# Node sums as nine fp32 rows, four banks and deeper steps between passes, and another order of sums and scores in the GAT passes

## The edit

The weights of the edges, and with them the sums of the weights at the nodes, are kept as nine fp32 rows (eight heads and the maximum's row) in place of three bf16 parts of nine rows each; the two operations of VectorE and the one of ScalarE that made the lower parts are gone, and the matmul that sums the weights takes the fp32 one-hot rows. The nine rows are turned to node rows by a transpose in place of a matmul with a constant matrix that also added the three parts. Four PSUM banks in place of two take the transposed sums between passes, and two in place of three the tables; the steps of `to_next` lie two batches further apart, and the ring of normalised rows holds 24 blocks in place of 8. In the two GAT passes all four quarters of the group before are summed and added ahead of the scores of the current group; in the other softmax passes the order stays.

```diff
-ZR = 27
+ZR = 9
...
+HN = {GAT1: 8, GCN: 24, GATV2: 24, ATTN: 24}
...
-        wm = sb("weights_and_max", [P, 2, GT, ZR], BF16)
-        wrest = sb("weights_rest", [P, P])
+        wm = sb("weights_and_max", [P, 2, GT, ZR])
...
-        b_acc, b_turn, b_table = (b_oht, b_feat), (b_keys, b_small), (b_sum0, b_sum1, b_e)
+        b_acc, b_turn, b_table = (b_oht, b_feat, b_keys, b_small), (b_sum0, b_w), (b_sum1, b_e)
...
@@ TensorE: table
-                        if some(t - 2):
-                            pe.wait_ge(tab_made.sem, tab_made.at(q, t - 2))
+                        if some(t - 1):
+                            pe.wait_ge(tab_made.sem, tab_made.at(q, t - 1))
...
@@ TensorE: aggregate
-                            pe.wait_ge(wm_low.sem, wm_low.at(q, gr.g + 1))
+                            pe.wait_ge(wm_made.sem, wm_made.at(q, gr.g + 1))
...
-                            last = mm(sums_of(path, u, j, ZR)[1], wm[:, gr.par, k, :], oh[:, gr.par * GT + k, 0:W],
+                            last = mm(sums_of(path, u, j, ZR)[1], wm[:, gr.par, k, :], oh_wide[:, u % 2, j * P:j * P + W],
...
@@ TensorE: body of a softmax pass
+                        early = q in (GAT1, GAT2)
+                        if before is not None and early:
+                            aggregate(before, 2)
+                            aggregate(before, 3)
                         turn_scores(gr)
                         turn_ends(gr)
-                        if before is not None:
+                        if before is not None and not early:
                             aggregate(before, 2)
                         turn_carry(gr)
-                        if before is not None:
+                        if before is not None and not early:
                             aggregate(before, 3)
                         turn_weights(gr)
...
@@ TensorE: turn_node_sums
-                        last = mm(b_w[:, 9 * i:9 * i + 9], node_columns(zacc, i), cst[0:ZR, C_S9:C_S9 + 9], start=True,
-                                  stop=True)
+                        last = tr(b_w[:, ZR * i:ZR * (i + 1)], node_columns(zacc, i), ident[0:ZR, 0:ZR])
...
@@ TensorE: turn_sums (turn_normed and loop_features in the same way)
-                    if some(b - 1):
+                    if some(b - 3):
                         read = out_made if q in (GAT1, GATV2, ATTN) else res_added
-                        pe.wait_ge(read.sem, read.at(q, b - 1))
+                        pe.wait_ge(read.sem, read.at(q, b - 3))
...
@@ TensorE: to_next (VectorE and ScalarE in the same way)
-                    for b in range(NB + 4):
+                    for b in range(NB + 6):
                         if b < NB:
                             residual(q, b)
-                        if b >= 4:
-                            table(nxt, b - 4)
-                        if 3 <= b < NB + 3:
-                            turn_hidden(nxt, b - 3)
+                        if b >= 6:
+                            table(nxt, b - 6)
+                        if 5 <= b < NB + 5:
+                            turn_hidden(nxt, b - 5)
...
@@ ScalarE: body of a softmax pass
                         func(wm[:, gr.par, :, 0:8], p_wm[gr.par].rearrange("p (h k) -> p k h", k=GT),
-                             ACT.Copy).then_inc(wm_hi.sem, 1)
+                             ACT.Copy).then_inc(wm_made.sem, 1)
...
-                        act.wait_ge(wm_rest.sem, wm_rest.at(q, gr.g + 1))
-                        func(wm[:, gr.par, :, 9:17], wrest[:, :].rearrange("p (h k) -> p k h", k=GT),
-                             ACT.Copy).then_inc(wm_mid.sem, 1)
...
@@ VectorE: softmax pass
-                    def split_rest(gr):
...
-                    def split_low(gr):
...
+                    def finish_before(before, starts):
+                        accumulate(before, 0, starts)
+                        for u in (2, 3):
+                            messages(before, u)
+                            accumulate(before, u - 1, starts)
+                        accumulate(before, 3, starts)
...
                         starts = windows(before) if before is not None else None
+                        early = q in (GAT1, GAT2)
+                        if before is not None and early:
+                            finish_before(before, starts)
                         if q in (GAT1, GAT2):
                             scores(gr)
...
-                        if before is not None:
+                        if before is not None and not early:
                             accumulate(before, 0, starts)
                         carry(gr)
-                        if before is not None:
+                        if before is not None and not early:
                             messages(before, 2)
                             accumulate(before, 1, starts)
                         rows(gr)
-                        if before is not None:
+                        if before is not None and not early:
                             messages(before, 3)
                             accumulate(before, 2, starts)
                         weigh(gr)
-                        if before is not None:
+                        if before is not None and not early:
                             accumulate(before, 3, starts)
-                        split_rest(gr)
-                        split_low(gr)
```

More of the change, by code:

```diff
@@ L71 @@
 VOFF = {GAT1: 0, GAT2: 0, GCN: 0, GATV2: 0, ATTN: 128}
-C_ID, C_IOTA, C_HM4, C_HX4, C_HX8, C_HZ, C_S9, C_DB, C_END = (
-    0, 128, 256, 260, 388, 516, 543, 552, 553)
+C_ID, C_IOTA, C_HM4, C_HX4, C_HX8, C_HZ, C_DB, C_END = (
+    0, 128, 256, 260, 388, 516, 525, 526)
 (V_AS1, V_AD1, V_B1, V_AS2, V_AD2, V_B2, V_BL, V_BR, V_ATT, V_BO, V_GW, V_GB, V_GM) = range(13)
@@ L222, in build @@
         node_c = sb("node_coefficients", [P, 2, NI, 8])
-        hn = oh_mem[:, 0:8 * P].rearrange("p (a b) -> p a b", b=P)
+        hn = oh_mem[:, :].rearrange("p (a b) -> p a b", b=P)
         oh_flat = oh_mem[:, :].bitcast(I32)
@@ L360, in build @@
         oh_widened = signal("one_hot_widened", per_group(4))
[L361 to L364, removed]
+        wm_made = signal("weights_and_max_made", per_group(1))
         pens_made = signal("row_pens_by_head_made", per_group(2))
@@ L672, in _ @@
             for n, w in ((0, W_1T), (1, W_2T)):
-                mm(b_w[:, 8 * n:8 * n + 8], wt(w), gat_cols[:, n, :], start=True, stop=True).then_inc(gat_mm, 1)
+                mm(b_e[:, 8 * n:8 * n + 8], wt(w), gat_cols[:, n, :], start=True, stop=True).then_inc(gat_mm, 1)
             def turn_hidden(q, b):
@@ L680, in turn_hidden @@
                 for j, i in enumerate(batch(b)):
-                    last = tr(b_turn[b % 2][:, j * P:(j + 1) * P], hn[:, i % 8, :], ident)
+                    last = tr(b_turn[b % 2][:, j * P:(j + 1) * P], hn[:, i % HN[q], :], ident)
                 last.then_inc(hn_turned.sem, 1)
@@ L696, in table @@
                     for t in parts_of(q, b):
-                        if some(t - 2):
-                            pe.wait_ge(tab_made.sem, tab_made.at(q, t - 2))
+                        if some(t - 1):
+                            pe.wait_ge(tab_made.sem, tab_made.at(q, t - 1))
                         for j, i in enumerate(part(q, t)):
-                            last = mm(b_table[t % 3][:, j * TF[q]:(j + 1) * TF[q]], hT_of[q][:, i, :], rhs, start=True,
+                            last = mm(b_table[t % 2][:, j * TF[q]:(j + 1) * TF[q]], hT_of[q][:, i, :], rhs, start=True,
                                       stop=True)
@@ L799, in turn_weights @@
                         if some(gr.g - 1):
-                            pe.wait_ge(wm_rest.sem, wm_rest.at(q, gr.g - 1))
+                            pe.wait_ge(wm_made.sem, wm_made.at(q, gr.g - 1))
                         if some(gr.g * 4 - 4):
@@ L882, in turn_sums @@
                         pe.wait_ge(added.sem, added.at(q, path.gcn_adds * GROUPS))
-                    if some(b - 1):
+                    if some(b - 3):
                         read = out_made if q in (GAT1, GATV2, ATTN) else res_added
-                        pe.wait_ge(read.sem, read.at(q, b - 1))
+                        pe.wait_ge(read.sem, read.at(q, b - 3))
                     for j, i in enumerate(batch(b)):
-                        last = tr(b_acc[b % 2][:, j * P:(j + 1) * P], node_columns(acc, i), ident)
+                        last = tr(b_acc[b % 4][:, j * P:(j + 1) * P], node_columns(acc, i), ident)
                     last.then_inc(acc_turned.sem, 1)
@@ L903, in turn_normed, with project @@
                     pe.wait_ge(gn_out.sem, gn_out.at(q, b + 1))
+                    if some(b - 3):
+                        pe.wait_ge(res_added.sem, res_added.at(q, b - 3))
+                    for j, i in enumerate(batch(b)):
+                        last = tr(b_acc[b % 4][:, j * P:(j + 1) * P], gn_cols[:, i, :], ident)
+                    last.then_inc(res_turned.sem, 1)
+                def project(q, b):
```

(50 more changed lines are left out.)

## The program it belongs to

```python
deg_isqrt = deg ** (-0.5)
h = jnp.maximum(_layernorm(x), 0.0)
x = x + gat(relu(gat(h, W1, a_src1, a_dst1, b1)), W2, a_src2, a_dst2, b2)   # 4 heads of 32
h = jnp.maximum(_layernorm(x), 0.0)
x = x + gcn(h, deg_isqrt, src, dst, edge_weight1, W, b)
h = jnp.maximum(_layernorm(x), 0.0)
x = x + gatv2_graphnorm(h, edge_attr_64, Wl, Wr, We, att, ...)               # 4 heads of 32
h = jnp.maximum(_layernorm(x), 0.0)
x = x + attention(h, Wq, Wk, Wv, Wo, ...)                                    # 8 heads of 16

def gat(x, W, a_src, a_dst, bias):
    h = (x @ W).reshape(n, H, C)
    e = leaky_relu(sum(h * a_src)[src] + sum(h * a_dst)[dst], 0.2)
    m = segment_max(e, dst)
    e = exp(e - m[dst])
    z = segment_sum(e, dst)
    alpha = e / (z[dst] + 1e-16)
    return segment_sum(alpha[:, :, None] * h[src], dst) + bias
```

## Where the time went without the edit

| | before |
|---|---|
| median of three runs | 3359.66 us (3358.79 to 3361.95) |
| the profiled execution's own time | 3361.52 us |
| its span in the profile | 3359.7 us |
| TensorE matmul (PE) busy | 2238.0 us, 67% |
| TensorE weight load (PEld) busy | 1933.0 us, 58% |
| VectorE (DVE) busy | 1731.5 us, 52% |
| ScalarE (ACT) busy | 603.6 us, 18% |
| GpSimd (POOL) busy | 2071.5 us, 62% |
| mean granted TensorE clock, share of full speed | 0.546 |

### One profiled run, no edit

How to read it: one execution, slowest core, us unless ns; L and a number is a source line. 1 busy time by engine, 2 the same in 40 slices (tenths; PEclk the granted TensorE clock), 3 DMA queues, 4 the chain that set the end, 5 groups by cost and what they waited for, 6 DMA issues and landing times.

```text
span 3359.7 us, 54014 instructions
## 1 busy us (share of the span) xinstructions
PE 2238.0 (67%) x14581; PEld 1933.0 (58%) x14581; DVE 1731.5 (52%) x5431; ACT 603.6 (18%) x1599; POOL 2071.5 (62%) x2136
## 2 busy tenths in 40 slices
PE   2777776567777755555555566666666687777887
PEld 2666665456666654555554455555555466666666
DVE  5444554344444431222223777777774566666664
ACT  2222222122222230000001111211213111111111
POOL 3777776477777627777772665665652655555550
PEclk7555555655555555555555666666665655555555
DMA  3222222122222203222221222222220332222221
GB/s 112 55 54 54 54 55 47 36 55 55 54 54 54 51 16 86 77 83 77 77 77 46 73 74 64 66 74 63 68 58 16 126 86 81 81 84 84 85 84 33
DMA packets 134118, 220.97 MB, mean 66 GB/s; under 512 B 54254, under 2 KB 80301, under 8 KB 133788
## 3 DMA queue, kind: packets, MB, share of 16 engines
q0 software_dynamic: 73216, 165.41, 19.2%
q1 hardware_dynamic: 60828, 54.73, 5.4%
HBM read 204.87 MB, written 15.10 MB: 65 GB/s over the span
## 4 chain that ended last, share of the span: by engine, by line
POOL 32%; PE 26%; issue 20%; DVE 14%; ACT 3%; DMA 2%; DVEq 2%; SPq 0%; ACTq 0%; POOLq 0%
POOL gathered_rows L588 32%; PE bank L767 5%; PE bank L754 4%; DVE scores L1441 4%; PE bank L717 3%; PE bank L749 3%; PE bank L856 2%; PE bank L700 2%; DVE edge_features L1429 2%; DMA gathered_rows<-gather_table,src_index 2%; PE bank L875 1%; PE bank L861 1%; ACT one_hot_t L1060 1%; DVE messages L1384 1%; PE bank L771 1%
## 5 line engine op out<-in xcount | busy, mean ns | idle before, releaser
L588 POOL DMA_INDIRECT gathered_rows<-gather_table,src_index x2080 | 1995.7, 959 | 975.9 <-issue 606.6
L767 PE MATMUL bank<-one_hot,messages 128*128 128x48 f32 x3328 | 759.1, 399 | 40.8 <-DVE acc L1404 24.0
L767 PEld LDWEIGHTS bank<-one_hot,messages 128*128 128x128 f32 x3328 | 700.4, 311 | 95.4 <-DVE acc L1404 64.1
L717 PE MATMUL bank<-identity,one_hot 128*48 128x128 bf16 x1664 | 239.1, 304 | 272.0 <-DVE one_hot L1355 216.6
L856 PE MATMUL bank<-one_hot,gathered_rows 128*128 128x48 f32 x832 | 201.4, 417 | 225.3 <-DMA gathered_rows<-gather_table,src_index 149.7
L717 PEld LDWEIGHTS bank<-identity,one_hot 128*48 128x48 bf16 x1664 | 152.8, 142 | 309.6 <-issue 304.1
L856 PEld LDWEIGHTS bank<-one_hot,gathered_rows 128*128 128x128 f32 x832 | 185.2, 327 | 241.7 <-issue 194.7
L1060 ACT ACTIVATE one_hot_t<-bank 48x512 bf16<-48x512 bf16 (+1 forms) x364 | 213.9, 588 | 468.4 <-PE bank L717 447.6
L1384 DVE TENSOR_TENSOR messages<-gathered_rows,bank 128x512 f32<-128x512 f32 x416 | 270.4, 670 | 1.8 <-issue 1.8
L1453 DVE TENSOR_TENSOR scores_sum<-bank,gathered_rows 128x64 f32<-128x64 f32 x52 | 13.3, 256 | 418.1 <-DMA gathered_rows<-gather_table,src_index 413.6
L1050 ACT ACTIVATE one_hot<-one_hot 128x192 f32<-128x192 bf16 x416 | 147.5, 356 | 434.4 <-PE bank L771 434.4
(11 more groups left out here) (200 smaller groups left out, 3105.5 us busy)
## 6 DMA issues: line engine op xcount, KB each, us to landing
gathered_rows<-gather_table,src_index POOLq DMA_INDIRECT x2080
edge_attr_ring<-in_edge_attr_dram SPq DMA_DIRECT2D x26, 512.0 KB
one_hot_t<-in_edge_attr_t_dram SPq DMA_DIRECT2D x52, 128.0 KB
edge_attr_ring<-in_edge_attr_t_dram SPq DMA_DIRECT2D x52, 128.0 KB, 2.6
window_rows<-window_table SPq DMA_DIRECT2D x208, 1.1 KB
window_rows<-window_table SPq DMA_DIRECT2D x104, 32.0 KB
gather_table<-node_rows SPq DMA_DIRECT2D x16, 198.0 KB, 3.0
gather_table<-node_rows SPq DMA_DIRECT2D x12, 256.0 KB, 2.3
```

The source lines that it names most:

```text
L588: g.indirect_dma_start(vring[:, par * GT + k, 0:ROWF[q]], None, gtab[q][:, :], bass.IndirectOffsetOnAxis(ap=idx_all[:, gr * GT + k:gr * GT ...
L717: last = tr(p_oht[q][t % 2][0:W, j * P:(j + 1) * P], oh[:, gr.par * GT + 4 * t + j, 0:W], ident_b[:, :])
L767: mm(sums_of(path, u, j, ZR)[0], msg[:, u % 2, j, :], oh_wide[:, u % 2, j * P:j * P + W], start=j == 0 or path is WIDE, stop=j == QT - 1 o ...
```

## Expected

In the GAT passes the chain of a group (23.0 us), not the gathers (20.0 us), was to set the period. Terms +155 - 26 - 25 - 4 = +100 us gave 3460 us, likely range 3375 to 3525.

## Timing with the edit

Run time went up by 2.0%.

The changed kernel took 3429.5 us (median of four runs, 3422.19 to 3432.66) against 3360.45 us: a ratio of 1.0203, with a 95% interval of 1.0184 to 1.0221. It is 69 us slower; 3460 us, in a range of 3375 to 3525, had been predicted.

The account below looks back on a forecast made before the run.

Parts of the forecast that it names:

- The GAT term: Both GAT passes: the new order makes a group one chain, 23.0 us against the gathers' 20.0; +155 us over 50 groups.
- The higher clock: GAT passes: TensorE runs four sums at its higher clock, gathers keep 20.0 us, about 3300 us; chance of faster 0.15.
- GATv2 and attention: These passes: the weights' split leaves the chain, longer fp32 sums give part back; -0.7 and -0.3 us a group, -26 us.
- The node sums: Turning them after four passes: plain transposes need one instruction per node column, not two; -6 us each, -25 us.
- Deeper steps and banks: Between passes: deeper steps and four banks give only -4 us, since engine order is mostly kept.

## Looking back

### Why the prediction was right

**The main cause.** The change is slower because its new order in the two GAT passes takes away an overlap that had been free. Before, half of a group's sums ran on TensorE while VectorE worked through the maxima and weights of the next group; a GAT group then took 20.0 us, which is 16 gathers of 1.25 us on GpSimd, and its scores stood waiting 7.46 us for gathered rows. With all four sums ahead of the scores, no sum runs beside the maxima any more: one-hots, four sums, scores, maxima, weights and again one-hots follow each other, 23.27 us a group, and GpSimd waits for a free place in its ring instead. Two runs show it from both sides. With the change and the old order a GAT group took 20.17 us and the kernel 3274.3 us, against 3429.5 with the new order: the order costs 155 us by these medians, which are of two sets of runs, and 151 us by the spans of the two profiled executions. With the new order as the only edit of the kernel before, a group took 23.11 us and the kernel 3510.8 us against 3357.2 before: 154 us.

**The GAT term: +155 us predicted.** The reasoning was to add up one chain from one group to the next: 4.46 us from the one-hots to the first sum, four sums of about 2.6, 1.1 for the remaining matmuls and adds, 7.0 from the scores to the weights, 23.0 us. Measured after were 313.28 to 318.25, 4.97 us (TensorE now ends the weights' transposes first); 11.66 us from the start of the first sum to the next scores; and 6.71 us from the scores to the end of the weights' last operation. The sum was right within 0.3 us a group, and the term within 6 us: the profile shows the two passes 160.7 us longer. The fp32 rows as the only edit, with the old order, made them 5.5 us longer.

**The higher clock.** The strongest way to the other side was that TensorE would run the four sums in a row at 2.4 GHz and let the gathers set the pace again. The granted clock of the group's stretch is 0.50, the 1.2 GHz level, so the sums stayed at 2.61 us each, 1.94 of them for the messages. The same eight matmuls took 0.99 us in the GATv2 pass, where the granted clock was 1.00; why it did not rise in the GAT group is not shown.

**GATv2 and attention: -26 us predicted.** The idea, that the split of the weights leaves the chain and the longer sums give part of that back, is borne out with the fp32 rows as the only edit: the two passes went from 682.4 to 656.8 us and from 702.0 to 692.8. In one GATv2 group of the kernel before, the next one-hots started 1.91 us after the start of the last addition of the sums; in one of the changed kernel, 0.16 us after it. The size was short: 28.2 and 9.3 us in the changed kernel, 37.5 together. Attention came out as estimated (0.36 us a group), GATv2 at 1.08 in place of 0.7. In the middle of the GATv2 pass the granted clock also rose, from 0.65 (1900 to 2500 us) to 0.71 (2000 to 2600 us); how much of the extra 0.4 us a group that explains was not separated.

**The node sums: -25 us predicted.** They were to halve, since a plain transpose is one instruction in place of the matmul's two. Each turn went from 12.07 to 2.98 us, four times less, so four turns gave 36.4 us. The step that was off is the assumption that one instruction would cost as much as before: 25 took 0.12 us each, where 50 had taken 0.24. The Trainium skill, in "TensorE: Matmul & The Clock Gate", section "Terms", says that the transpose mode of weight loads and matmuls on trn2 is 4x faster for FP32. The trace agrees in size, with 12.07 to 2.98 us, though the rows also fell from 27 to 9, and no run separates the two.

**Deeper steps and banks: -4 us predicted.** The estimate rested on the order of the engines' work between passes staying mostly as it was. In proportion this was mis-sized most. The kernel with all of the change but the order and the kernel with the fp32 rows alone differ in the banks and the steps only: 3274.3 against 3294.2 us, 19.9 us by the medians and 14.6 by the spans. Two stretches gained, 7.5 us before the GCN pass and 14.0 in and after it. One lost, as nothing in the prediction had said: 4.9 us between GATv2 and attention. There the matmuls of the tables start later in the changed kernel (14.2 us after the first transpose of the normed rows in place of 10.4), and four tables' matmuls take 3.19 us in place of 2.85. The first fits the deeper steps and the second the two banks in place of three, but no run separates these two parts.

In sum +155 - 26 - 25 - 4 = +100 had been forecast and +69 came. The loss was 6 us larger than forecast (160.7) and the three gains 33.5 us larger in all (37.5, 36.4 and 14.6), which takes the sum to +72; the last 3 us are not assigned. The mechanism of the loss was right and so was its size; the three gains had the right sign and were all set too low, so the total lies 31 us under the forecast and inside the range.

### What to carry to other kernels

When one engine's stream sets the pace of a loop, the wait of the others is room that a reordering can use up: before work is moved ahead of a dependent step, add up the loop's longest chain from one iteration to the next as it would then be, and compare that with the stream. Work that is off the chain costs nothing until it is put in series; here no operation was added by the order, and as the only edit it still cost 154 us. When a change has several parts, run each without the others: this one held 83 us of gains, which the order turned into a loss.

### What the runs showed of the hardware

In a GAT group of the changed kernel TensorE's granted clock stayed at 0.50 through 10.93 us of matmuls, nearly all of them fp32 sums over 48 columns, in which the profile has the engine busy all the time. In the GATv2 pass eight of these matmuls took 0.99 us with a granted clock of 1.00, against 1.94 us in the GAT pass. At the lower level a sum of the weights of four tiles over 48 columns took 0.81 us with nine fp32 rows (eight instructions) against 0.34 us with 27 bf16 rows (four instructions): with the wider type, a third of the rows cost more. Transposes of nine fp32 rows to nine columns took 0.12 us each in a row of 25. A gather of 128 rows started every 1.25 us on GpSimd where nothing held it back.
